# Cross-attention with image tokens: the last two batches' output pieces reordered, and PSUM banks of their own for the last batch

**Trace summary.** The page is one execution under the profiler, slowest core; times in us unless marked ns, Lnnn a source line. Parts: engine busy times, 40 slices in busy tenths (PEclk is TensorE's granted clock), DMA queues, the critical chain, the costliest instruction groups (busy, mean ns, idle before and its releaser), DMA issues.

```text
span 904.4 us, 24664 instructions
## 1 busy us (share of the span) xinstructions
PE 868.8 (96%) x6634; PEld 837.8 (93%) x6634; DVE 744.3 (82%) x3878; ACT 713.3 (79%) x2637; POOL 530.9 (59%) x646
## 2 busy tenths in 40 slices
PE   5789999999999999999999999999999999999995
PEld 4678999999999999999999999999999999999984
DVE  5268888889888888988888898888888888889983
ACT  4578888888888888888888888888888888888851
POOL 6745567755556776555577655557765555775210
PEclk9899999999999999999999999999999999999996
DMA  7545454554445544544554554455554444544310
GB/s 275 135 112 145 105 138 136 138 138 128 131 119 137 139 135 134 133 128 120 136 141 131 141 131 128 121 135 140 137 135 133 128 123 132 140 110 106 95 51 29
DMA packets 71258, 116.50 MB, mean 129 GB/s; under 512 B 15360, under 2 KB 45520, under 8 KB 71120
## 3 DMA queue, kind: packets, MB, share of 16 engines
q1 hardware_dynamic: 70592, 114.75, 46.8%
q10 hardware_dynamic: 528, 0.17, 0.1%
HBM read 41.79 MB, written 10.81 MB: 58 GB/s over the span
## 4 chain that ended last, share of the span: by engine, by line
PE 92%; ACT 3%; DVE 2%; POOL 1%; issue 1%; DMA 1%; SPq 0%; POOLq 0%; DVEq 0%; ACTq 0%
PE yP L531 32%; PE sharedP L400 18%; PE stP L515 9%; PE scoresP L490 8%; PE sharedP L426 4%; PE sharedP L461 4%; PE sharedP L444 4%; PE sharedP L446 3%; PE sharedP L467 2%; PE sharedP L430 2%; PE sharedP L448 2%; PE stP L502 2%; PE sharedP L436 1%; PE sharedP L453 1%; ACT prob L673 1%
## 5 line engine op out<-in xcount | busy, mean ns | idle before, releaser
L531 PE MATMUL yP<-rhs,probT 116*128 116x138 f32 x2560 | 353.4, 280 | 0.0
L673 ACT ACTIVATE prob<-scoresP,nm 128x116 f32<-128x116 f32 x1280 | 351.0, 364 | 0.0
L531 PEld LDWEIGHTS yP<-rhs,probT 116*128 116x128 f32 x2560 | 323.6, 189 | 1.3
L859 DVE SCALAR_TENSOR_TENSOR yp<-yP,prob 128x116 f32<-128x116 f32 x1280 | 276.5, 270 | 13.0 <-PE yP L531 12.7
L826 DVE TENSOR_REDUCE nm<-scoresP 128x4 f32<-128x464 f32 x320 | 202.5, 633 | 48.4 <-PE scoresP L490 48.0
L689 ACT ACTIVATE probT<-stP 116x512 f32<-116x512 f32 x320 | 193.3, 604 | 16.2 <-PE stP L515 16.2
L490 PE MATMUL scoresP<-ks,qs 96*128 96x240 f32 x640 | 135.8, 294 | 6.9 <-ACT prob L673 6.9
L515 PE MATMUL stP<-qs,ks 100*116 100x256 f32 x640 | 138.2, 297 | 0.8 <-ACT probT L689 0.7
L1100 POOL TENSOR_TENSOR clo<-cT,cvhi 128x464 fp32r<-128x464 f32 x32 | 37.7, 1177 | 133.3 <-DVE fsh L941 133.1
L490 PEld LDWEIGHTS scoresP<-ks,qs 96*128 96x128 f32 x640 | 101.7, 191 | 9.3 <-ACT prob L673 5.6
L859 DVE DVE_READ_ACCUMULATOR yp<-yP,prob 128x1 f32 x1280 | 103.1, 81 | 0.0
(11 more groups left out here) (141 smaller groups left out, 1820.5 us busy)
## 6 DMA issues: line engine op xcount, KB each, us to landing
xT<-in_xt SPq DMA_DIRECT2D x32, 384.0 KB, 3.4
qs<-qhi SPq DMA_DIRECT2D x128, 96.0 KB, 2.1
ks<-kdhi SPq DMA_DIRECT2D x128, 90.0 KB, 2.1
xn_both<-in_x SPq DMA_DIRECT2D x32, 320.0 KB, 3.1
out_y<-y_both SPq DMA_DIRECT2D x32, 320.0 KB, 2.6
qs<-qhi SPq DMA_DIRECT2D x128, 64.0 KB, 2.0
cT<-in_ctxt SPq DMA_DIRECT2D x32, 240.0 KB, 3.8
ks<-kdhi SPq DMA_DIRECT2D x128, 60.0 KB, 2.0
```

The lines of the kernel that those rows point to most:

```text
L531: last = mm(yP[u % 2][:, q, h * YW:(h + 1) * YW], probT[:, u % 2, h, q * P:(q + 1) * P], rhs[b % 2][:, PAIR_AT[u], h * ZW:h * ZW + YW], st ...
L673: last = nc.scalar.activation(prob[:, u, k, :], sc[:, k, 0:T], ACT.Exp, bias=nm[:, u // HALF, k // 2, k % 2, u % HALF:u % HALF + 1])
L859: last = v.scalar_tensor_tensor(yp[:, 2 * q + h, :], yP[u % 2][:, q, at:at + T], 1.0, prob[:, u, 2 * q + h, :], ALU.mult, ALU.mult, accum_ ...
```

**Old kernel.**

| what | value |
|---|---|
| time, median of 3 | 904.94 us (904.16 to 906.55) |
| the profiled execution: time, span | 906.17 us, 904.4 us |
| TensorE matmul busy | 868.8 us, 96% |
| VectorE busy | 744.3 us, 82% |
| ScalarE busy | 713.3 us, 79% |
| last products of the last unit end | 881.2 us from the span's start |
| last add ends, span ends | 901.6 us, 904.4 us |

**Computes.**

```python
q = heads(x @ W_q); k_t, v_t = heads(text @ W_k), heads(text @ W_v)
probs_t = softmax(q @ k_t.T * attn_scale)
text_out = probs_t @ v_t
attn_scores = q @ k_ip.T * attn_scale
qsem = l2norm(probs_t @ text);  ip_n = l2norm(ip)
fused = attn_scores + 0.5 * (qsem @ ip_n.T)
probs_ip = softmax(fused) * spatial_mask[:, None]
out = (text_out + probs_ip @ v_ip) @ W_out + b_out + x
```

**Modification.** The second output piece of batch 29 goes from step 2 of pass 32 to step 9 of pass 31. In pass 32 the two-tile piece and the first output piece of batch 30 leave their steps; they and its second output piece follow behind the last unit's products. The last batch's pieces are issued by a new function: its image probabilities use bank `stP`, the third tile `scoresP[0]`, the two others `scoresP[1]`, and its output halves one half each of `yP[0]`; the transposes of the text output start the accumulation, and the products with the low part of the image probabilities end it. The third tile's output products of both halves come first. Each output half of the last batch has a store of its own. The order of VectorE's work follows.

```diff
+        def bank_of(piece, b):
+
+            if b < B - 1 or piece not in (PIP, TILE2, TILES01, OUT0, OUT1):
+                return sharedP
+            return {PIP: stP, TILE2: scoresP[0], TILES01: scoresP[1]}.get(piece)
+
+        def last_out(q):
+
+            return yP[0][:, q, 0:C]
+
+        def piece_at(b, s):
+
+            piece, off = PIECES[s]
+            if b == B - 1 and s == UNITS - 1:
+                return OUT1, B - 3
+            if b == B and piece in (OUT1, TILES01, OUT0) or b > B:
+                return piece, -1
+            return piece, b + off
...
+                if b == B - 1:
+                    for q in range(QB):
+                        sp.wait_ge(*free_of(OUT0 + q, b))
+                        sp.dma_start(rows[:, q, :], y[b % 2][:, q, :]).then_inc(stored[b % 2], 16)
+                    return
...
+            def last_batch():
+
+                b = B - 1
+                vb = vbd[b % 2]
+                tiles = (2, 0, 1)
...
+                pe.wait_ge(exp_done, ALL)
+                pe.wait_ge(zlo_done, ALL)
+                pe.wait_ge(on_done, B)
+                for m in tiles:
+                    for q in range(QB):
+                        mm(tile(m, q * P, P), on[b % 2][:, q, m * P:m * P + ROWS[m]], ident[:],
+                           start=m != 1 and q == 0, stop=False, is_transpose=True, skip_group_check=True)
+                pe.wait_ge(pip_done, B)
+                for q in range(QB):
+                    last = tr(bank_of(PIP, b)[0:H * N_IP, q * P:(q + 1) * P], pip[b % 2][:, q, :], ident[:])
+                last.then_inc(bank_mm, 1)
+                pe.wait_ge(vbd_ready, B)
+                pe.wait_ge(pipT_high, B)
+                for m in tiles:
+                    for half in range(2):
+                        ip_part(m, half, pipThi)
+                pe.wait_ge(*free_of(PIP, b))
+                ip_part(2, 0, pipTlo, True).then_inc(bank_mm, 1)
+                ip_part(0, 0, pipTlo, True)
+                ip_part(1, 0, pipTlo, True).then_inc(bank_mm, 1)
...
+                pe.wait_ge(*free_of(TILE2, b))
+                for q in range(QB):
+                    out_part(q, 2, oThi, Wohi, first=True)
+                    out_part(q, 2, oTlo, Wolo, rows=BIAS_LO + 1)
+                pe.wait_ge(oT_done, 2 * B)
+                for q in range(QB):
+                    for m in range(KC - 1):
+                        out_part(q, m, oThi, Wohi)
+                        out_part(q, m, oThi, Wolo)
+                    if q == 0:
+                        pe.wait_ge(*free_of(TILES01, b))
+                    out_part(q, 0, oTlo, Wohi)
+                    out_part(q, 1, oTlo, Wohi, last=True).then_inc(bank_mm, 1)
...
-            for b in PASSES:
+            for b in range(B + 1):
                 for s in range(UNITS):
-                    piece, off = PIECES[s]
-                    bank_piece(piece, b + off)
+                    bank_piece(*piece_at(b, s))
...
+            for piece in (TILES01, OUT0, OUT1):
+                bank_piece(piece, B - 2)
+            last_batch()
...
-                    if s == 2:
+                    if s == 2 and b < B:
                         output(b - 3, 1)
                     if s == 5:
                         low_output(b - 2, TILE2)
-                    if s == 6:
+                    if s == 6 and b != B:
                         low_output(b - 2, TILES01)
-                    if s == 8:
+                    if s == 8 and b != B:
                         output(b - 2, 0)
+                    if s == 9 and b == B - 1:
+                        output(B - 3, 1)
+                    if s == 9 and b == B:
+                        output(B - 2, 0)
+                    if s == 9 and b == B + 1:
+                        output(B - 1, 1)
                     evac_zlo(*unit(b, s - 8))
                     if s == 0:
                         ip_probs(b - 2)
+                        if b == B + 1:
+                            output(B - 2, 1)
...
                     if s == 7:
                         norms(b - 1)
+                        if b == B:
+                            low_output(B - 2, TILES01)
```

More of the change, by code:

```diff
@@ L327, in store @@
                     return
+                rows = out[b].rearrange("(q p) c -> p q c", p=P)
+                if b == B - 1:
[3 more added lines that the diff above has]
+                    return
                 sp.wait_ge(*free_of(OUT1, b))
-                sp.dma_start(out[b].rearrange("(q p) c -> p q c", p=P), y[b % 2][:]).then_inc(
-                    stored[b % 2], 16)
+                sp.dma_start(rows, y[b % 2][:]).then_inc(stored[b % 2], 16)
             load_first()
@@ L361, in _ @@
             for par in range(2):
-                sp.wait_ge(stored[par], 16 * (B // 2))
+                sp.wait_ge(stored[par], 16 * (B // 2 + ((B - 1) % 2 == par)))
         @block.tensor
@@ L533, in products, with tile, ip_part, out_part @@
                 last.then_inc(y_mm, 1)
+            def last_batch():
+                b = B - 1
+                vb = vbd[b % 2]
+                tiles = (2, 0, 1)
+                def tile(m, at=0, n=S):
+                    bank = bank_of(TILE2 if m == 2 else TILES01, b)
+                    return bank[0:ROWS[m], m % 2 * S + at:m % 2 * S + at + n]
+                def ip_part(m, half, p, last=False):
+                    return mm(tile(m), vb[:, half, m * P:m * P + ROWS[m]], p[:], start=False, stop=last,
+                              skip_group_check=True)
+                pe.wait_ge(exp_done, ALL)
[18 more added lines that the diff above has]
+                ip_part(1, 0, pipTlo, True).then_inc(bank_mm, 1)
+                def out_part(q, m, o, w, rows=P, first=False, last=False):
+                    return mm(last_out(q), o[0:rows, m, q * P:(q + 1) * P], w[0:rows, m, :], start=first,
+                              stop=last, skip_group_check=True)
+                pe.wait_ge(*free_of(TILE2, b))
[11 more added lines that the diff above has]
+                    out_part(q, 1, oTlo, Wohi, last=True).then_inc(bank_mm, 1)
@@ L644, in bank_piece @@
                 elif piece == PIP:
-                    copy(pipThi[:], sharedP[0:H * N_IP, 0:S]).then_inc(pipT_high, 1)
+                    copy(pipThi[:], bank_of(PIP, b)[0:H * N_IP, 0:S]).then_inc(pipT_high, 1)
                 elif piece == TILE2:
-                    copy(oThi[0:ROWS[2], 2, :], sharedP[0:ROWS[2], 0:S])
-                    copy(oTlo[0:ROWS[2], 2, :], sharedP[0:ROWS[2], 0:S]).then_inc(oT_done, 1)
+                    tile2 = bank_of(TILE2, b)[0:ROWS[2], 0:S]
+                    copy(oThi[0:ROWS[2], 2, :], tile2)
+                    copy(oTlo[0:ROWS[2], 2, :], tile2).then_inc(oT_done, 1)
                 elif piece == TILES01:
-                    copy(oThi[:, 0:2, :], sharedP[:, 0:2 * S].rearrange("p (m s) -> p m s", m=2)
+                    copy(oThi[:, 0:2, :], bank_of(TILES01, b)[:, 0:2 * S].rearrange("p (m s) -> p m s", m=2)
                          ).then_inc(oT_done, 1)
@@ L966, in low_pip @@
                 dve.wait_ge(pipT_high, b + 1)
-                v.tensor_tensor(pipTlo[:], sharedP[0:H * N_IP, 0:S], pipThi[:].bitcast(f32),
+                v.tensor_tensor(pipTlo[:], bank_of(PIP, b)[0:H * N_IP, 0:S], pipThi[:].bitcast(f32),
                                 ALU.subtract).then_inc(bank_free, 1)
@@ L975, in low_output @@
                     dve.wait_ge(oT_done, 2 * b + 2)
-                    v.tensor_tensor(oTlo[:, 0:2, :], sharedP[:, 0:2 * S].rearrange("p (m s) -> p m s", m=2),
+                    v.tensor_tensor(oTlo[:, 0:2, :],
+                                    bank_of(TILES01, b)[:, 0:2 * S].rearrange("p (m s) -> p m s", m=2),
                                     oThi[:, 0:2, :].bitcast(f32), ALU.subtract).then_inc(bank_free, 1)
@@ L979, in low_output @@
                     dve.wait_ge(oT_done, 2 * b + 1)
-                    v.tensor_tensor(oThi[ROWS[2]:P, 2, :], sharedP[0:ROWS[2], 0:S],
+                    v.tensor_tensor(oThi[ROWS[2]:P, 2, :], bank_of(TILE2, b)[0:ROWS[2], 0:S],
                                     oThi[0:ROWS[2], 2, :].bitcast(f32), ALU.subtract).then_inc(bank_free, 1)
@@ L989, in output @@
                     wait(dve, stored[b % 2], 16 * (b // 2))
-                v.tensor_tensor(y[b % 2][:, q, :], sharedP[:, 0:C], xn[b % 2][:, q, :], ALU.add
+                done = last_out(q) if b == B - 1 else sharedP[:, 0:C]
+                v.tensor_tensor(y[b % 2][:, q, :], done, xn[b % 2][:, q, :], ALU.add
                                 ).then_inc(bank_free, 1)
```

**Forecast.** Bound by TensorE up to the last unit's products, then by a chain of waits through TensorE, ScalarE and VectorE. Terms 1.5 + 4.7 + 0.3 = 6.5 us, taken as about 7: 897.9 us, between 895.0 and 900.3.

**After the run.** The edit saved 1.0% of the run time.

The changed kernel takes 896.87 us (median of 5, 894.09 to 898.3) against 906.55 us of the kernel before in the same comparison (median of 5). The ratio is 0.9896, 95% interval 0.988 to 0.9912: by this ratio about 9.4 us less, more than the 7 us forecast and inside the range given.

What follows compares the result with a forecast made beforehand.

Steps and rivals of the forecast that it cites:

- The last products end 1.9 us earlier.: Last unit's products on TensorE: with batch 30's two-tile piece and batch 29's second output piece moved, they end about 1.9 us earlier.
- not 0.5: Transposes of the row maxima: put behind batch 29's second output piece, they start some 0.5 us later than 867.05.
- The norms begin 2.2 us earlier; about 0.7 us of it is given back in their chain, and 1.5 us are left at pip.: Norms and softmax: norm2c starts about 2.2 us earlier; batch 30's copy and subtraction lie in the chain; 1.5 us kept.
- The chain behind them falls from 14.1 to 9.4 us.: From pip's transposes to the end of the last add: 9.4 us instead of 14.1, so 4.7 us less.
- nine small products at 2.2 us: Link of the last batch's new chain, between the 0.4 us copy and the third tile's copies and subtraction: 2.2 us.
- sixteen output products: Last batch's output products before the final add: about 4.6 us at the half clock, with a short wait.
- a full clock would take off another 3 us: Products of the last batch's chain: 3 us less if the clock were full throughout; not in the sum.
- its likeliest case: Whole kernel: 6.5 us less, about 7 us if the clock stays up somewhat longer than 886 to 888; 897.9 us.
- The last store is 0.3 us shorter.: End of the kernel: the last store is half as large, perhaps 0.3 us less.

**Why the prediction was right in sign and range, and where it was short.**

The forecast was about 7 us less, and 9.4 us were measured. The main cause of the measured 9.4 us is that the last batch's chain from the transposes of pip (its image probabilities) to the last add became shorter: 14.1 us before, 6.3 us after. Two things shortened it. The trips through one PSUM bank, one piece after another, became two runs of matmuls with a part of the copies beside them: with the last batch in banks of its own and batches 29 and 30 in their old order, the chain took 8.6 us with the clock mostly at 0.50. And TensorE's clock stayed at 1.00 with the whole change: in the kernel before, unread matmuls in TensorE's waits held the clock up and cut the chain to 10.1 us with every trip left in place. From there to the change's 6.3 us, at the same clock, the last batch's own banks are worth 3.8 us, of which 0.7 us are the transposes of the text output, which now stand ahead of pip's. Their price hangs on the order of counting: 5.5 us for the banks when counted first, then 2.3 us for the clock; or 4.0 us for the clock first, then 3.8 us for the banks.

Point by point, with the forecast's step in italics:

- *The last products end 1.9 us earlier.* Right in direction, too large: 25.4 us from the last batch's first row-max transposes to the end of the products before, 24.2 us after, 1.2 us less. The last batch's second transposes of the row maxima came 0.7 us later, not 0.5, and VectorE fell behind: it sat idle 0.80 us for ScalarE's copy of batch 30's image probabilities, and the last products then waited 0.18 us for VectorE to empty their bank.
- *The norms begin 2.2 us earlier; about 0.7 us of it is given back in their chain, and 1.5 us are left at pip.* That some is given back was right: the norms began 1.65 us earlier, pip was ready 1.2 us earlier, because ScalarE's and VectorE's work on batch 30's tiles (0.6 and 0.7 us) went in between. Pip's transposes, for which TensorE was not free at once, started 1.0 us earlier.
- *The chain behind them falls from 14.1 to 9.4 us.* This is the step that failed. The links of the new chain were named rightly; two of them were sized with the half clock: nine small products at 2.2 us, and sixteen output products "at the half clock of this stretch" at about 4.6 us. In the trace of the changed kernel they took 1.0 and 2.65 us, the clock was 1.00 throughout, and the chain was 6.3 us. The forecast took the clock of that stretch from the kernel before, although the change filled TensorE's idle time just ahead of it with batch 30's pieces. That the clock went with the pieces is shown by putting them back: with the last batch's own banks but the old order of batches 29 and 30, TensorE was busy 0.30 of the 2 us ahead, the clock fell to 0.50, and the same sixteen products took 4.2 us. The pieces are not enough by themselves: with them moved and the last batch still in the one bank, the clock fell one window of 2 us later than before, and the last batch's two tiles and output halves ran at 0.50. The forecast did say that a full clock would take off another 3 us; into its likeliest case it took only about half a us for a clock that stays up somewhat longer.
- *The last store is 0.3 us shorter.* 0.5 us: from the end of the last add to the end of the span 2.8 us before, 2.3 us after, with half the bytes in the last store.

On the clock the Trainium skill, "TensorE: Matmul & The Clock Gate", Part 1, "What's actually happening", says that "activity releases the throttle". This case's traces agree: the chain of the kernel before ran at 0.50 when TensorE waited in it, and at 1.00 when unread matmuls filled the waits.

Not tried by itself is whether the transposes ahead of pip's help. In the trace of the change they took 0.65 us between batch 30's last product and pip's transposes, at a time when pip was ready; in the old chain with the waits filled they took 0.7 us behind pip's. What moving them alone would change has not been measured.

**What to carry to other kernels.**

A tail without enough work is priced twice: by its waits, and by TensorE's clock, which here the waits pulled down (4.0 of the 14.1 us). When a change moves work into or out of the idle time ahead of a chain, take the clock of that chain as open, and work the sum out at both levels. In a tail, banks that the main loop no longer needs are free: give each piece one, so that copies run beside products.

**What was not expected of the hardware.**

- Thirty-six matmuls whose results nobody reads, put into TensorE's waits at the end, made the kernel before faster by 0.46% (0.3 to 0.61%), about 4.2 us.
- The clock fell at different distances from the last unit's products: some 5 to 7 us behind them before, 9 to 10 us with only the pieces of batches 29 and 30 reordered, and over 12 us with the change, where it came only after the last matmul.
- With half the bytes in the last store, the way from the last add to the end was about 0.5 us shorter (2.81 to 2.30 us), where the first of the two halves had been issued ahead of it.
